# Output projection of all sixteen tiles interleaved with the last head pair of a distance-attention kernel

### What is the reference?

```python
P = layernorm(x) @ W_in + b_in                 # per head: Q, K, V, G of 64 columns each
W = (EPS + cdist(Q, K)) ** -2                  # EPS = 1e-4
W = W / (EPS + W.sum(-1, keepdims=True))
H = G * (W @ V)
x = x + (H @ W_out + b_out)                    # b_out is added to every row
x = x + layernorm(x) @ sign(W_ffn).T
```

### What was edited?

NEARLY goes from 13 to 16, so that all 32 half-tile groups of the output projection over pairs 0 to 6 are computed during the last pair. A group takes three half-blocks (3 matmuls, 3 matmuls, then 1 matmul and the row of ones) where it took four (2, 2, 2, then 1 and the row of ones), and VectorE adds it in the block in which its third half-block falls. The end stage keeps one matmul per half tile. The last three tiles of xt get memory of their own (two of them new, taken from a smaller DMA scratch area; the third where sq was), so that they are loaded with the others and no longer after the last scores, and GpSimd's additions of b_out to them go. Small statistics tiles and the row of ones move to where vt is. ScalarE takes the sign tiles in the order 4, 1, 3 around the first two tiles' normalization and copy, where it was 3, 3, 1, 1.

```diff
-NEARLY = 13
+NEARLY = 16
...
-    nc = bass.Bass("TRN2", target_bir_lowering=False)
+    nc = bass.Bass("TRN2", target_bir_lowering=False, dynamic_dma_scratch_size=8192)
...
+    o_xt = [place(4096), place(4096)]
...
-    onerow = at("onerow", [1, 128], F32, o_sq)
+    onerow = at("onerow", [1, 128], F32, o_vt)
...
-               + [o_v[1] + 4096 * i for i in range(3)])
+               + o_xt + [o_sq])
...
+    EARLY_ADD = {EARLY0 + (3 * g + 2) // 2: g for g in range(2 * NEARLY)}
...
-        sync.wait_ge(s_S, NU)
-        sync.wait_ge(s_av, NU)
-        for t in range(NEARLY, NTO):
-            sync.dma_start(out=xt[t][:], in_=x_h[t * 128:(t + 1) * 128, :]).then_inc(s_xt[t], 16)
...
-        def early_outproj(j, part):
-            g = (j - EARLY0) // 2
-            step = 2 * ((j - EARLY0) % 2) + part
+        def early_outproj(j, half_block):
+            h = 2 * (j - EARLY0) + half_block
+            g, step = h // 3, h % 3
...
-            for p in range(2 * step, min(2 * step + 2, NPAIR - 1)):
+            for p in range(3 * step, min(3 * step + 3, NPAIR - 1)):
...
-            if step == 3:
+            if step == 2:
                 tensor.matmul(ppb[g % 2], onerow[:], boutb[0:1, half * 512:(half + 1) * 512],
                               start=False, stop=True).then_inc(s_pm, 1)
...
-            first = NPAIR - 1 if t < NEARLY else 0
+            p = NPAIR - 1
             for half in range(2):
-                for p in range(first, NPAIR):
...
-            early = NB - BPP <= b < NB and 0 <= j - EARLY0 < 4 * NEARLY
+            early = NB - BPP <= b < NB and 0 <= j - EARLY0 < 3 * NEARLY
...
-            elif b < NB and 0 <= b % BPP - B0 - EARLY0 < 4 * NEARLY and (b % BPP - B0 - EARLY0) % 2 == 1:
-                add_early((b % BPP - B0 - EARLY0) // 2)
+            elif b < NB and b % BPP - B0 in EARLY_ADD:
+                add_early(EARLY_ADD[b % BPP - B0])
...
-        signs(0, 3)
+        signs(0, 4)
         deviation(0)
-        signs(3, 6)
+        signs(4, 5)
         copy_turned(0)
-        signs(6, 7)
+        signs(5, 8)
         deviation(1)
-        signs(7, 8)
         copy_turned(1)
...
-        gpsimd.wait_ge(s_bo, 16)
-        for t in range(NEARLY, NTO):
-            gpsimd.wait_ge(s_xt[t], 16)
-            gpsimd.tensor_tensor(out=xt[t][:], in0=xt[t][:], in1=boutb[:], op=ALU.add).then_inc(s_xb, 1)
```

More of the change, by code:

```diff
@@ L138, in build_nc @@
     xn2T = [at(f"xn2T{i}", [128, D], BF16, o_last + 4096 + 2048 * i) for i in range(2)]
[L139 to L143, removed]
+    bns2 = [at(f"bns2{i}", [128, 12], F32, o_vt + 512 + 64 * i) for i in range(2)]
+    mv2 = [at(f"mv2{i}", [128, 2], F32, o_vt + 640 + 32 * i) for i in range(2)]
+    rs2 = [at(f"rs2{i}", [128, 1], F32, o_vt + 704 + 32 * i) for i in range(2)]
+    nm2 = [at(f"nm2{i}", [128, 1], F32, o_vt + 768 + 32 * i) for i in range(2)]
+    ns2 = [at(f"ns2{i}", [128, 1], F32, o_vt + 832 + 32 * i) for i in range(2)]
     es = contextlib.ExitStack()
@@ L195, in build_nc @@
     s_xt = [sem(f"xt_loaded{i}") for i in range(NTO)]
-    s_xb = sem("xb")
     s_sg = sem("sgn")
@@ L463, in early_outproj @@
             t, half = g // 2, g % 2
-            for p in range(2 * step, min(2 * step + 2, NPAIR - 1)):
-                i = tensor.matmul(ppb[g % 2], Hp[p][:, t * 128:(t + 1) * 128],
-                                  woutb[:, p * D + half * 512:p * D + (half + 1) * 512],
-                                  start=(p == 0), stop=False)
-            if step == 3:
+            for p in range(3 * step, min(3 * step + 3, NPAIR - 1)):
+                tensor.matmul(ppb[g % 2], Hp[p][:, t * 128:(t + 1) * 128],
+                              woutb[:, p * D + half * 512:p * D + (half + 1) * 512],
+                              start=(p == 0), stop=False)
+            if step == 2:
                 tensor.matmul(ppb[g % 2], onerow[:], boutb[0:1, half * 512:(half + 1) * 512],
@@ L525, in out_proj @@
                 tensor.wait_ge(s_x1, t - 1)
-            first = NPAIR - 1 if t < NEARLY else 0
+            p = NPAIR - 1
             for half in range(2):
-                for p in range(first, NPAIR):
[L529 to L532, removed]
+                i = tensor.matmul(pS[t % 2][:, half * 512:(half + 1) * 512],
+                                  Hp[p][:, t * 128:(t + 1) * 128],
+                                  woutb[:, p * D + half * 512:p * D + (half + 1) * 512],
+                                  start=True, stop=True)
             i.then_inc(s_o, 1)
@@ L775, in residual @@
             vector.wait_ge(s_o, t + 1)
[L776 to L779, removed]
+            vector.wait_ge(s_pe, 2 * t + 2)
             vector.tensor_tensor(out=xt[t][:], in0=pS[t % 2][:], in1=xt[t][:], op=ALU.add).then_inc(s_x1, 1)
```

### Where does the old version spend its time?

The page is one execution under the profiler, slowest core; times in us unless marked ns, Lnnn a source line. Parts: engine busy times, 40 slices in busy tenths (PEclk is TensorE's granted clock), DMA queues, the critical chain, the costliest instruction groups (busy, mean ns, idle before and its releaser), DMA issues.

```text
span 2107.5 us, 27933 instructions; the slowest of 8 cores (2102.6 to 2107.5 us)
## 1 busy us (share of the span) xinstructions
PE 1735.1 (82%) x7340; PEld 611.7 (29%) x7340; DVE 1701.8 (81%) x1919; ACT 1993.0 (95%) x1726; POOL 1933.5 (92%) x599
## 2 busy tenths in 40 slices
PE   5977888788877888788877888788887888898988
PEld 2422232222222232222322222222322222222334
DVE  6878788887888788877888788877888788888886
ACT  4699999999999999999999999999999999999974
POOL 4389999999999999999999999999999999999930
PEclk9999999999999999999999999999999999999999
DMA  8500101010010101010010101010010002500022
GB/s 242 147 4 1 26 2 26 1 26 1 1 26 1 26 1 26 1 26 1 1 26 1 26 1 26 1 26 1 1 26 1 15 1 66 181 31 0 1 90 101
DMA packets 16453, 63.60 MB, mean 30 GB/s; under 512 B 3120, under 2 KB 3504, under 8 KB 15152
## 3 DMA queue, kind: packets, MB, share of 16 engines
q1 hardware_dynamic: 13088, 49.75, 8.1%
q0 software_dynamic: 3216, 12.06, 3.3%
HBM read 50.93 MB, written 8.39 MB: 28 GB/s over the span
## 4 chain that ended last, share of the span: by engine, by line
ACT 43%; PE 24%; issue 16%; DVE 15%; DMA 1%; ACTq 1%; DVEq 0%; SPq 0%
ACT yr L875 24%; ACT yr L886 18%; DVE yr L681 12%; PE pS L407 8%; PE pp L331 5%; PE pA L508 5%; PE pp L341 3%; PE pp L556 1%; DMA xst<-x 1%; PE pS L529 1%; DVE bns L665 1%; PE pS L380 1%; DVE bns L785 0%; ACTq L870 0%; ACT xn L924 0%
## 5 line engine op out<-in xcount | busy, mean ns | idle before, releaser
L986 POOL TENSOR_TENSOR wr<-yr 128x2048 bf16<-128x2048 f32 x512 | 1837.4, 3599 | 26.8 <-ACT yr L886 17.5
L681 DVE SCALAR_TENSOR_TENSOR yr<-yr,pS 128x1024 f32<-128x1024 f32 x1024 | 1205.2, 1217 | 334.9 <-ACT yr L875 330.2
L875 ACT ACTIVATE yr<-pS 128x1024 f32<-128x1024 f32 x1024 | 1020.3, 1065 | 22.0 <-PE pS L407 19.0
L886 ACT ACTIVATE yr<-yr 128x2048 f32<-128x2048 f32 x512 | 1000.6, 1955 | 0.0
L407 PE MATMUL pS<-Qh,Kh 68*128 68x512 bf16 x2048 | 615.8, 382 | 326.6 <-DVE yr L681 322.4
L508 PE MATMUL pA<-wr,Vs 128*128 128x512 bf16 x2048 | 704.3, 385 | 0.4 <-POOL wr L986 0.4
L407 PEld LDWEIGHTS pS<-Qh,Kh 68*128 68x128 bf16 x2048 | 141.3, 97 | 726.8 <-issue 707.9
L508 PEld LDWEIGHTS pA<-wr,Vs 128*128 128x128 bf16 x2048 | 187.5, 97 | 334.1 <-issue 139.5
L331 PE MATMUL pp<-XnT,Wkq 128*128 128x512 bf16 x768 | 224.8, 381 | 2.4 <-ACT Vs L844 1.3
L331 PE MATMUL pp<-XnT,Wvg 128*128 128x512 bf16 x768 | 223.0, 379 | 0.9 <-ACT Vs L844 0.9
L341 PE MATMUL pp<-sq,esum 128*24 128x512 f32 x168 | 102.7, 698 | 0.0
(11 more groups left out here) (72 smaller groups left out, 788.4 us busy)
## 6 DMA issues: line engine op xcount, KB each, us to landing
xst<-x SPq DMA_DIRECT2D x32, 512.0 KB, 5.6
xt<-x SPq DMA_DIRECT2D x16, 512.0 KB, 15.3
y<-xt SPq DMA_DIRECT2D x16, 512.0 KB, 2.6
Kh<-st SPq DMA_DIRECT2D x14, 512.0 KB
Wkq<-w_kq POOLq DMA_DIRECT2D x8, 512.0 KB, 6.0
Wvg<-w_vg POOLq DMA_DIRECT2D x8, 512.0 KB, 5.7
wffn<-w_ffn SPq DMA_DIRECT2D x1, 4096.0 KB, 35.4
Qh<-st SPq DMA_DIRECT2D x14, 256.0 KB
```

Of the source, the lines that this page charges most:

```text
L681: vector.scalar_tensor_tensor(out=yr[:, o:o + 1024], in0=yr[:, o:o + 1024], scalar=0.5 / EPS, in1=pS[u % 2][:], op0=ALU.add, op1=ALU.mult) ...
L875: scalar.activation(out=yr[:, o:o + 1024], in_=pS[u % 2][:], func=AF.Abs_reciprocal_sqrt).then_inc(s_p1, 1)
L886: scalar.activation(out=yr[:, o:o + 2048], in_=yr[:, o:o + 2048], func=AF.Abs_reciprocal_sqrt, bias=EPS * EPS, scale=2.0 * EPS).then_inc(s ...
L986: gpsimd.tensor_tensor(out=wr[b % YB][:], in0=yr[:, o:o + 2048], in1=yr[:, o:o + 2048], op=ALU.mult).then_inc(s_sq, 1)
```

### How fast was the old version?

| | |
|---|---|
| time, median of 3 | 2109.28 us |
| profiled execution | 2109.58 us, span 2107.5 us |
| TensorE / VectorE / ScalarE / GpSimd busy | 82% / 81% / 95% / 92% |
| 1900 to 1950 us: TensorE / VectorE / ScalarE / GpSimd | 45.06 / 41.34 / 49.92 / 49.25 us busy of 50 |
| 2060 to 2080 us: TensorE / VectorE / ScalarE | 19.59 / 15.11 / 10.55 us busy of 20 |
| granted TensorE clock in both stretches | 1.00 |

### Did it help?

The edit hardly moved the run time (+0.25%).

The changed kernel takes 2116.73 us in the median (before: 2110.47 us beside it), a ratio of 1.0025 with a 95% interval of 1.0013 to 1.0037: slower by a quarter of a per cent, which is outside the noise.

A forecast was written before the change was run, and what follows sets the result against it. The prediction took ScalarE and GpSimd to set the pace in the last pair and TensorE in the end stage. It summed 2109.3 + 10 - 8 - 1.5 = about 2110 us, range 2101 to 2118 us.

The forecast's parts named there:

- The end stage: After the last pair, where TensorE sets the pace: three tiles at 4.7 us instead of 7.35 us save 8.0 us.
- the signs: End stage: signs done before the second tile's normalization remove the first tile's feed-forward wait of 1.82 us; counted as 1.5 us.
- The row of ones in the first half: Last pair, every third block: the f32 matmul of about 1.1 us makes second scores 0.6 us later than ScalarE wants.
- the row "in 16 blocks", and nothing else: Last pair: the row's delay in 16 blocks, 16 x 0.6 = 10 us, was the only loss counted there.
- TensorE runs out of room: Last pair, 32 groups in 48 blocks: every third block loses 1.3 us, 21 us in all, 2121 us; no separate chance given.

### Why was the prediction right in its range, and 5 us short in one term?

The forecast was 2110 us, practically no change, in a range of 2101 to 2118 us; the measured time is 2116.7 us beside 2110.5 us for the kernel before. That is a slowdown of 6 us where none was forecast, and only 1.3 us inside the upper end of the range; the term that was forecast too high (10 us for the row, measured 8.3 us) hid a part of those that were missing. The main cause of the measured slowdown is where the f32 row-of-ones matmul falls: ScalarE sets the pace in the last head pair and reads two score tiles a block; what TensorE does in the first half of a block stands ahead of the second tile's scores. With the same 32 groups and the same matmuls, but the row always in the second half of a block, the last pair is 8.7 us shorter (span 2104.4 us instead of 2113.2 us), and the kernel is no longer slower than before (2106.18 and 2108.78 us). In the other direction, letting the row change places with one bf16 matmul of the first half, in the kernel before, lengthened the last pair by 19.0 us.

- **The end stage: right for the tiles, too high for the signs.** The forecast gave 8.0 us for the last three tiles, since sixteen matmuls of output projection become two, and 1.5 us for the signs. The stage shrank by 8.9 to 9.1 us. Three tiles at 7.35 us became tiles at 4.66 us, (7.35 - 4.66) x 3 = 8.1 us. Putting the old order of signs back lengthened the end stage by only 0.7 to 0.9 us, though TensorE's wait for the last sign grew from 0.21 to 1.66 us.
- **The row of ones in the first half: right, nearly in size.** The forecast said that it makes the second scores 0.6 us late in each of 16 blocks, 10 us. The block went from 3.61 to 4.13 us, 0.52 us, 16 x 0.52 = 8.3 us. The row holds TensorE for 1.05 us (its start at 1912.34 to the next matmul at 1913.39), in the place of 0.22 us for a bf16 one. The Trainium skill, "FP8 and Floating Point Precision", section "TensorE Precision Notes", says that true FP32 takes 4 passes; by that 4 x 0.216 = 0.86 us would be an estimate, and the trace has 0.19 us more.
- **The step that failed: the row "in 16 blocks", and nothing else, as the whole cost of the last pair.** The term was 10 us and measured 15.2 us (204.7 to 219.9 us). The forecast found the second scores only 0.2 to 0.3 us early, but asked only of the row whether it used that up. The blocks with three bf16 matmuls in the first half also used it up: 3.86 us instead of 3.61 us, 16 x 0.25 = 4.0 us. It takes both the third matmul (0.22 us) and the 0.22 us that TensorE spends at semaphores (the flags by which engines wait for one another) that are long fulfilled: the same waits stood at each group's start before and cost next to nothing with two matmuls (blocks of 3.65 us). Without five of them, and with the row in the second half, these blocks take 3.64 us.
- **Further parts that were not seen.** In every eighth block VectorE turns (transposes) the sums by which W is divided, and then frees a score bank late. In two of the blocks behind it the row came on top (4.88 us in place of 4.13 us, 1.5 us in all). In two others the granted clock fell to about 0.5, and they took 5.82 and 5.52 us; in the kernel with the row in the second half the same two took 4.66 and 4.36 us at full clock, 2.3 us less. That these 2.3 us are the clock's alone is not shown, as the two kernels differ in the place of the row too. The same two at full clock, and a third of 4.31 us, in which VectorE turns the reciprocals back, are still 0.80 + 0.50 + 0.45 = 1.75 us over 3.86 us. The sum over 3.61 us a block is 8.3 + 4.0 + 1.5 + 2.3 + 1.75 = 17.85 us. The kernel before had already lost 2.6 us over 3.61 us a block, in blocks of 3.64 to 3.86 us. That leaves 15.25 us, and 15.2 us were measured.
- **The rival "TensorE runs out of room": not so.** It stood in the forecast with 2121 us, nearer to the measured 2116.7 us than its sum of 2110 us. But with no row at all, 34 us less of TensorE's work, the span is 2103.2 us, only 1.2 us below the kernel that has all of the work and the row in the second half (about 2.5 us, by an estimate, without a fall of the clock that the former had). Busy time (47 of 50 us in the last pair) did not set the loss; the order within a block did.

What stays open is why the clock fell. It fell twice in the last pair of the changed kernel (0.57 granted from 1860 to 1864 and from 1956 to 1960 us), nine times in the kernel before with the row moved into the first half, and once with no row at all, at 40 of 50 us busy. It did not fall in the kernel before, nor with the row in the second half, where TensorE was busy for 47.1 to 47.6 of 50 us. Nor did every fall cost time: around five of the nine, four blocks took 15.95 to 16.07 us, and 15.96 us at full clock. No run here singles the cause out.

### What carries over to other kernels?

Where an engine that sets the pace is fed by TensorE through two banks, filler work has a budget for each gap between feeding matmuls, not for the stage: read from the timeline how early each feeding matmul ends, and put the long pieces in the gap that has room. When pieces are repacked, list what falls into each gap anew, waits included; a period of three blocks put a piece of 1.05 us where a period of two never had it. One-time semaphores are worth asking for once: here asking for five of them at each of 32 group starts instead of at the first alone cost 3.0 us. With both mended the repacking paid (ratio to the kernel before 0.9966, interval 0.994 to 0.9992).

### What did the runs show of the hardware that was not expected?

Semaphores that are long fulfilled are not free on TensorE: with five fewer at a group's start the next matmul came 0.22 us sooner (0.43 us after the start of the scores, and not 0.65 us). The granted clock can fall to half in a stretch in which TensorE has little idle time: in the changed kernel it was busy for 1.55 of the 2 us ahead of the first fall, and between the two falls for 85.2 of 90 us, at a granted clock of 1.00. The Trainium skill, "TensorE: Matmul & The Clock Gate", section "What's actually happening", ties the lower level to an idle engine. The traces here don't bear out a single idle stretch as the cause: the longest ahead of the fall at 1860 us was 0.64 us, while 0.98 us in the same kernel (up to 1923.96 us) and 1.63 us in the kernel with no row (up to 1857.47 us) were followed by none.
